# A graph-attention, routed-expert and GCN kernel: 65-element rows in the head products, gates ahead of the second tile's transposes, other counts of idle products

## The diff under test

Each row of the head products has 65 elements instead of 66; the buffers keep their sizes and places (ROOM), and the used part of each lies packed at its start. Five identity products are issued at the beginning (two before, three after the transposes of the edges). The transposes of the attention weights move from the fourth to the sixth counting chunk. The gates of tile 0 are issued ahead of the transposes of tile 1, and ScalarE copies tile 0's transposes before it normalises tile 1. In routing six idle products instead of nine stand before the first expert slot; in the joint 28 instead of 24 stand before the first transposes.

```diff
--- before.py
+++ after.py
@@ -32,7 +32,8 @@
 RING = 8
 SHARES = ((0, 112), (112, P))
 EDGE_SHARES = ((0, 80), (80, EC // 2))
-DP = DH + 2
+DP = DH + 1
+ROOM = DH + 2
 GROUPS = ((0, 4), (4, 7), (7, 10))
 SPREAD = 60.0
 TINY = 1e-35
@@ -158,8 +159,8 @@
             nc.gpsimd.tensor_tensor(x, x, minus_half[:, 0:x.shape[1]], ALU.pow).then_inc(s_ra, 1)
 
         rows = ExitStack()
-        region = sb(rows, "region", [128, NT * H * DP])
-        FT = region[0:P, :].rearrange("p (t h d) -> p t h d", t=NT, h=H)
+        region = sb(rows, "region", [128, NT * H * ROOM])
+        FT = region[0:P, 0:NT * H * DP].rearrange("p (t h d) -> p t h d", t=NT, h=H)
         XI = region[0:P, 0:NT * D].rearrange("p (t d) -> p t d", t=NT)
         gat = ExitStack()
         A12 = sb(gat, "A12", [P, NT, 2 * H])
@@ -176,16 +177,17 @@
         onesr = sb(edge, "onesr", [H, P])
         ones = sb(edge, "ones", [128, 1])
         early = ExitStack()
-        low = sb(early, "low", [128, NT * 6 * DP])
+        low = sb(early, "low", [128, NT * 6 * ROOM])
         ohs_a = sb(early, "ohs_a", [P, 6, N], F16)
-        sb(early, "unused", [128, NT * 6 * DP - 6 * N // 2])
-        zz = sb(early, "zz", [128, 2 * NT * DP + 2 * N])
+        sb(early, "unused", [128, NT * 6 * ROOM - 6 * N // 2])
+        zz = sb(early, "zz", [128, 2 * NT * ROOM + 2 * N])
         early.close()
         heads = ExitStack()
         with ExitStack() as aside:
-            side = sb(aside, "side", [128, NT * 6 * DP])
-        X = sb(heads, "X", [P, 2, NT, 6, DP], F32R)
-        T12 = sb(heads, "T12", [P, 2, NT, DP])
+            side = sb(aside, "side", [128, NT * 6 * ROOM])
+        X = sb(heads, "X", [P, 2, NT * 6 * ROOM], F32R)[:, :, 0:NT * 6 * DP].rearrange(
+            "p b (t k d) -> p b t k d", t=NT, k=6)
+        T12 = sb(heads, "T12", [P, 2, NT * ROOM])[:, :, 0:NT * DP].rearrange("p b (t d) -> p b t d", t=NT)
         a2b = sb(heads, "a2b", [P, 2, N])
         s_xi, s_small, s_gw1 = sem("x_again"), sem("small_in"), sem("gcn_w1_in")
         s_rows = [sem(f"rows_in{t}") for t in range(NT)]
@@ -753,11 +755,18 @@
 
             @block.tensor
             def _(pe):
+                def warm_up(n):
+
+                    for _ in range(n):
+                        nc.tensor.matmul(pf[:, 2, 0:128], ident[:, :], ident[:, :], start=True, stop=True)
+
                 pe.wait_ge(s_ident, 2)
+                warm_up(2)
                 pe.wait_ge(s_ef, 1)
                 for n in range(4):
                     nc.tensor.transpose(pct[0:P, n * 85:n * 85 + 85], edgef[:, n, :],
                                         ident[0:85, 0:85]).then_inc(s_et, 1)
+                warm_up(3)
                 def turn_projections():
 
                     pe.wait_ge(s_w, 6 * 16)
@@ -853,7 +862,7 @@
 
                 for n, (t, c) in enumerate(STEPS):
                     k, at = slot_of(n)
-                    if n == 3:
+                    if n == 5:
                         turn_projections()
                     if n == 9:
                         project_attention()
@@ -908,12 +917,13 @@
                 def gates_of_tiles():
 
                     pe.wait_ge(s_wg, 32)
-                    for t in range(NT):
+                    gates(0)
+                    turn_z(1)
+                    for t in range(1, NT):
                         if t + 1 < NT:
                             turn_z(t + 1)
                         gates(t)
-                        if t:
-                            turn_gates(t - 1)
+                        turn_gates(t - 1)
                     turn_gates(NT - 1)
 
                 def keep_busy(exact, bank, n):
@@ -1077,7 +1087,7 @@
 
                     pe.wait_ge(s_eid, 1)
                     experts = [expert_of(pe, j) for j in range(2)]
-                    keep_busy(exact, O[:, 1, 2, :], 9)
+                    keep_busy(exact, O[:, 1, 2, :], 6)
                     turn_slots(0)
                     first_layer(0)
                     turn_slots(1)
@@ -1132,7 +1142,7 @@
                     pe.wait_ge(s_pjs, KF)
                     pe.wait_ge(s_yc, NS)
                     nc.tensor.transpose(pa[0:NT, 0, 0:P], dinv[:, :], ident[0:P, 0:P]).then_inc(s_drt, 1)
-                    keep_busy(exact, pw[:, 1, 1, :], 24)
+                    keep_busy(exact, pw[:, 1, 1, :], 28)
                     turn_z(0)
                     pe.wait_ge(s_gw1, 48)
                     for t in range(NT):
@@ -1441,8 +1451,8 @@
                         head(2 * q + 1, 1)
                         head(2 * q + 2, 0)
                     head(H - 1, 1, last=True)
+                    copy_zt(0)
                     z_of(1)
-                    copy_zt(0)
                     evict(H - 1, 1, 2)
                     gates_of_tiles()
                     routed()
```

## The program it belongs to

```python
# layer 0, attention over edges, all 12 heads share W (64 x 64)
ft = einsum('nhd,od->nho', layernorm(x), W)
a1, a2 = sum(ft * attn_l), sum(ft * attn_r)
e = leaky_relu(a1[src] + a2[dst], 0.2)
w = exp(e - segment_max(e, dst)[dst])
x = x + relu(segment_sum(w / denom[dst] * ft[src], dst) + einsum('nhd,od->nho', hv, W_res))
# layer 0, four experts, one per node by the gate's argmax
top = argmax(layernorm(x) @ Wg + bg)
x = x + (gelu(z @ W1[top] + b1[top]) @ W2[top] + b2[top])
# layer 1: two GCN convolutions (h = x @ W, normalised sum over edges), then a feed-forward block
```

## The kernel as it stood

| | |
|---|---|
| median of three runs | 1021.78 us (1020.6 to 1023.49) |
| the profiled execution: its own time, and its span | 1026.36 us, 1024.5 us |
| TensorE busy | 989.0 us (97%) |
| VectorE, ScalarE busy | 598.0 us (58%), 312.9 us (31%) |
| chain of waits that ended last | TensorE 89%, VectorE 4%, issue 2% |
| L961 (264 columns) and L958 (132 columns) | 1,200 and 1,080 products, busy 277.5 and 244.1 us |
| window 300 to 500 us | TensorE busy 191.95 us, VectorE 173.08 us |
| granted clock at 449 to 452, 452 to 455, 455 to 457 us | 1.00, 0.72, 0.56 |
| granted clock at 486 to 489, 489 to 492, 492 to 495 us | 0.74, 0.69, 1.00 |
| granted clock at 621 to 624, 624 to 627, 627 to 630 us | 1.00, 0.50, 0.93 |
| nine idle products of routing (L923) | 487.94 to 491.63 us, the first transposes of gathered rows start at 491.47 us |
| GpSimd's second gather, which waits for the first to land | starts at 490.71 us |

### One profiled run, no edit

One profiled execution on the slowest core, in us unless ns is written; L12 is line 12 of the kernel. 1 busy time (PEld: TensorE's weight loads), 2 busy tenths in 40 slices (PEclk: granted clock), 3 DMA queues, 4 the chain that ended last, 5 costly groups with the idle time before them and its releaser, 6 DMA issues.

```text
span 1024.5 us, 15870 instructions
## 1 busy us (share of the span) xinstructions
PE 989.0 (97%) x5707; PEld 799.3 (78%) x5707; DVE 598.0 (58%) x1264; ACT 312.9 (31%) x888; POOL 67.5 (7%) x134
## 2 busy tenths in 40 slices
PE   7999999999999999999899999999999999999997
PEld 5777678999999999986566665667997557888884
DVE  7887799999999999995223237541111112333231
ACT  2444353665565566433111121221111110110100
POOL 2100000000000000132222211000000000000000
PEclk9999999999999999999999999999999999999999
DMA  6000010111111111016772539123001005001101
GB/s 160 2 1 1 1 55 4 48 39 38 38 48 46 52 37 37 13 59 248 219 265 86 185 124 287 46 75 118 1 1 46 1 1 171 26 30 31 31 12 51
DMA packets 40017, 69.99 MB, mean 68 GB/s; under 512 B 21074, under 2 KB 24926, under 8 KB 39448
## 3 DMA queue, kind: packets, MB, share of 16 engines
q1 hardware_dynamic: 37321, 58.85, 18.3%
q0 software_dynamic: 2080, 10.23, 3.0%
q10 hardware_dynamic: 559, 0.16, 0.1%
HBM read 50.10 MB, written 19.12 MB: 68 GB/s over the span
## 4 chain that ended last, share of the span: by engine, by line
PE 89%; DVE 4%; issue 2%; ACT 1%; DMA 1%; POOL 0%; ACTq 0%; DVEq 0%; POOLq 0%; SPq 0%
PE O L961 19%; PE pw L1127 15%; PE pc L831 8%; PE pa L1156 7%; PE O L958 6%; PE pw L1189 6%; PE ph L1052 5%; PE py L1073 5%; PE pa L1201 3%; PE pf L796 3%; PE pw L1215 2%; PE pf L831 2%; PE O L898 1%; PE pct L808 1%; PE pt L1117 1%
## 5 line engine op out<-in xcount | busy, mean ns | idle before, releaser
L961 PE MATMUL O<-X,masks 125*125 125x264 f32 x1200 | 277.5, 331 | 0.0
L958 PE MATMUL O<-X,CSR 125*125 125x132 f32 x1080 | 244.1, 226 | 0.0
L961 PEld LDWEIGHTS O<-X,masks 125*125 125x125 f32 x1200 | 220.1, 186 | 0.1
L1779 DVE SCALAR_TENSOR_TENSOR masks<-a2b,NA,CSR 125x375 fp32r<-125x375 f32 (+1 forms) x360 | 212.1, 649 | 6.3 <-PE O L961 4.8
L958 PEld LDWEIGHTS O<-X,CSR 125*125 125x125 f32 x1080 | 203.3, 188 | 0.0
L2040 DVE SCALAR_TENSOR_TENSOR UL<-pw,dinv,UH 125x768 fp32r<-125x768 f32 x20 | 20.4, 1018 | 109.6 <-ACT UH L1513 109.6
L1127 PE MATMUL pw<-W 128*125 128x384 f32 x240 | 80.8, 494 | 1.0 <-ACT W L1506 1.0
L831 PE MATMUL pc<-ohs_a,ohd 125*125 125x512 f16 x375 | 78.6, 349 | 1.6 <-DVE ohs_a L1589 1.6
L1127 PE MATMUL pw<-region,xr_or_h 128*125 128x384 f32 x240 | 77.6, 486 | 0.0
L1127 PEld LDWEIGHTS pw<-region,xr_or_h 128*125 128x125 f32 x240 | 45.0, 188 | 32.1
L1127 PEld LDWEIGHTS pw<-W 128*125 128x125 f32 x240 | 45.0, 191 | 31.8 <-issue 2.8
(11 more groups left out here) (252 smaller groups left out, 1441.8 us busy)
## 6 DMA issues: line engine op xcount, KB each, us to landing
a2b<-a_rows SPq DMA_DIRECT2D x12, 610.4 KB
W<-in_L_ffn_W SPq DMA_DIRECT2D x4, 1152.0 KB
WM<-in_L_ffn_W SPq DMA_DIRECT2D x4, 1152.0 KB
xr_or_h<-in_x SPq DMA_DIRECT2D x10, 336.0 KB
XH<-in_x SPq DMA_DIRECT2D x12, 280.0 KB
z_rows<-region SPq DMA_DIRECT2D x10, 336.0 KB
region<-y_rows SPq DMA_DIRECT2D x10, 336.0 KB
x_rows<-xr_or_h SPq DMA_DIRECT2D x10, 336.0 KB
```

The costliest lines, as they stand in the source:

```text
L958: nc.tensor.matmul(O[0:P, bank, d - d0, 2 * DP:4 * DP], CSR[:, s, d * P:(d + 1) * P], X[:, buf, s, 4:6, :].rearrange("p k d -> p (k d)"), ...
L961: ins = nc.tensor.matmul(O[0:P, bank, d - d0, 0:4 * DP], kept, X[:, buf, s, 0:4, :].rearrange("p k d -> p (k d)"), start=s == 0, stop=s == ...
L1779: nc.vector.scalar_tensor_tensor(masks[:, s, 0:(d1 - d0) * P], a2b[:, buf, d0 * P:d1 * P], NA1[:, s, bass.ds(h, 1)], CSR[:, s, d0 * P:d1 * ...
```

## Measured

The edit hardly moved the run time (-0.33%).

The changed kernel takes 1019.59 us (median of 17 runs, 1017.89 to 1022.22), the kernel before 1023.81 us (17 runs beside them, 1020.5 to 1024.99). The ratio is 0.9967, with a 95% interval of 0.9958 to 0.9977: faster by 3.4 us, between 2.4 and 4.3 us; the two medians lie 4.2 us apart, near the upper end of that interval. The forecast was 8.0 us less, 1013.8 us, from a median of 1021.78 us.

What follows compares the result with a forecast made beforehand. TensorE was taken to bound the kernel, busy for 989 us of the 1024.5 us span. Terms 2.0 + 2.5 + 1.8 + 0.8 + 0.9 = 8.0 us gave 1013.8 us, range 1009 to 1019 us.

Steps and rivals of the forecast that it cites:

- Beginning: At the kernel's start: two further chunks fill a DMA wait, identity products raise the clock some 5 us earlier; 2.5 us.
- Gates: Between tile 0's and tile 1's transposes: gates fill TensorE's 2.26 us gap and the full clock is kept; 1.8 us.
- Padding column: In the head stage's 1,200 pairs: four columns fewer save 1.7 ns a pair, 2.0 us in all.
- slowdown from rows of odd length: In the heads: odd offsets from 65-element rows might cost 10 ns a pair, 12 us, about 1026 us; slower given 0.04.
- Routing: Before the first expert slot: six idle products instead of nine give back 0.8 us.
- Joint: At the first twelve projection products: four more idle products shrink the lull ahead; even chance of 1.9 us, counted 0.9 us.

## Looking back

### Why the prediction failed in size: the clock fell onto an expert layer, and two terms met another limit

The direction was right, and the time was outside the range: 1013.8 us (1009 to 1019) was forecast and 1019.59 us measured, a gain of 3.4 us (2.4 to 4.3) against 8.0. The main cause of the shortfall is the removal of three idle products in routing. It was to give 0.8 us and cost 1.2 us in the pair of profiles, because the half clock then fell onto the first expert layer (5.61 us in place of 4.13). The gain that is there lies at the beginning (2.1 us) and at the gates (1.8 us) in that pair, and nearly all of it is time at the half clock that fell away, not idle time that was filled; 0.9 us came from the padding column.

**Beginning: right in size, wrong in part of its cause.** The forecast was that two more chunks of counting fill a wait for a DMA, that identity products help to bring the full clock sooner, and that the two together give 2.5 us; 2.07 us was seen. Without the identity products, and with the two extra chunks still ahead of the wait for the attention weights, the heads start at 169.50 us, against 169.49 us in the changed kernel and 171.56 us before. In both, the chunk at about 10.7 us is the first at the full rate (0.69 us). Before, a wait of 0.94 us stood behind the third chunk, and chunks of about 1 us went on past 14 us. So moving the transposes of the attention weights behind two more chunks carries this gain, and it does so through the clock: without the identity products TensorE idles 6.6 us up to its first products with the transposed attention weights (at 15.31 us), as it did before (6.7 us, up to 17.35 us), since waits of 0.30 and 0.67 us came where 0.94 us went. The size varies between executions: a kernel with the order of before started its heads at 170.8 us, as the wait was 0.40 us there.

**Gates: right in size, and the clock did it, not the filled gap.** The forecast was that the first gates fill a wait of 2.26 us and that the full clock is kept: 1.8 us; 1.77 us was seen. But TensorE's idle time in the stage only went from 2.26 to 2.06 us, as two waits of 1.03 us for ScalarE's copies took the place of the one. The rest is the clock: the second tile's transposes took 0.86 us in place of 1.35, and the first gates 1.45 us in place of 2.55. With the old order put back into the changed kernel the stage took 27.52 us in place of 25.95 us, with a wait of 2.26 us and a granted clock of 0.51 behind it.

**Padding column: mechanism half right, size wrong.** The forecast took 1.7 ns off the wide product's step and left the narrow one alone: 2.0 us in all. It had read the two steps as 0.13 and 0.10 us; their means are 124.2 and 106.3 ns. The wide step did shrink, by 1.5 ns (124.2 to 122.6 ns between weight loads, before rounding), but the narrow step grew by 0.8 ns (106.3 to 107.1 ns), and 0.9 us arrived. The stage is steady enough to tell: from the first to the last wide product it took 278.2 us before and 277.2 us in all six profiles with rows of 65. With 66 columns less in the wide product, in a kernel otherwise as before, the two steps level at 109.0 and 109.2 ns. So part of what the wide step loses returns in the narrow one; that the pair nears a floor of about 218 ns, set by the two weight loads together, fits but was not tested with a still narrower product. The failing step was to treat 106 ns as the load's own fixed price. The Trainium skill ("TensorE: Matmul & The Clock Gate", section "LDWEIGHTS (loading the stationary operand)") gives a load as its columns over 1.2, an estimate of 104 ns for 125 columns; the 106 to 109 ns of these traces lie just above it. No slowdown from rows of odd length shows: the whole stage became 0.9 us shorter.

**Routing: wrong, in sign.** The forecast was that six idle products in place of nine give back 0.8 us. Seen in the pair of profiles: 1.2 us lost, 0.3 us earlier to the first expert layer and 1.5 us more in it. Two steps of the forecast failed.

First, it was read from the idle products ending 0.8 us after the gathered rows had landed that three fewer give 0.8 us back. Those nine ran at the half clock in that execution, in 3.69 us; at the full clock nine take 2.36 us and end just as the rows land. And sooner transposes meet the next wait almost at once. VectorE, which copies their result, takes a branch ahead of the copy, starts its next instruction 2.8 us later and then loads four registers. Before, this ended at 491.95 us and the transposes at 492.29 us, so only 0.3 us was to be had; in the changed kernel the loads ended at 487.26 us and the transposes at 486.61 us. The page puts that idle time down to TensorE. With the loads moved behind the first copies the way from the idle products to the first layer fell from 5.35 to 4.77 us. For the pause behind the branch the Trainium skill ("Runtime: NRT & Kernel Launch", section "Instruction fetch mechanics") says that a taken branch to code that is not held already waits for a fetch by DMA. The traces agree as far as they go: in all eight profiles an 8 KB packet of an instruction queue starts about 1.0 us behind this branch, inside the pause (482.95 us in the changed kernel). Which engine it served they do not show, and no run varied the pause.

Second, the idle products were counted as cost only. They also keep the half clock off the work behind them. With six and the waits as in the changed kernel, the first expert layer took 5.61, 5.71, 6.04 and 6.99 us in four profiles of four kernels; with nine it took 4.13 us in all three (before, the changed kernel with nine, and the kernel with the narrower head product). In the kernel before the half clock lay on the nine themselves (0.50 from 487.5 to 490.8 us) and was over when the layer began; in the other two it did not fall there. With nine put back alone, the median was 1018.12 us, five of six runs lay at 1017.8 to 1018.2 us, and four of six had a mean clock of 1.00; the changed kernel's 17 runs spread from 1017.9 to 1022.2 us around 1019.59, and none of them had 1.00. The 95% intervals of the two ratios overlap (0.9938 to 0.9968 and 0.9958 to 0.9977), so it is the traces and the clocks that show this, not the size in the time. Six do not always lose the clock: with the register loads moved, which shortened the idle time ahead of the layer from 1.97 to 1.42 us, the profiled execution kept it. Nor is it always the six that lose it: in the 6.04 us case the clock stood at 0.50 from 483.3 us, and the six started at 484.06 us. This is the largest single piece of the shortfall: 0.8 us forecast and 1.2 us lost, about 2 of the 4.6 us. By the same pair of profiles the padding column is short by 1.1 us and the beginning by 0.4 us; the joint's 0.9 us, if it is no gain, nearly makes up the rest, as an estimate.

**Joint: the even chance was not a gain of the change.** The forecast gave four more idle products 0.9 us, half of the 1.9 us that the half clock cost there; the pair of profiles shows 1.79 us, since before the twelve projection products took 5.80 us at the half clock and after 4.11 us. But with 24 idle products put back alone they took 4.11 us too, and also in the kernel with the narrower head product, which has 24. So the half clock falls there in some executions only, in one of three profiles with 24 idle products. In the five profiles with 28 it never did, too few to tell a small effect from none. Where the clock did not fall, the stage took 12.6 and 12.7 us with 24 idle products and 12.7 to 13.2 us with 28, so the four more seem to cost some 0.3 us. The profile that the forecast was read from was of a long execution, 2.55 us above the median of 17 runs; its half-clock stretches were taken for what every execution pays.

**The baseline.** The forecast's absolute number started from a median of three runs, 1021.78 us. Seventeen runs gave 1023.81 us. That put the forecast 2.0 us too low, more than the 0.6 us by which the measured time lies above the range; the measured gain does not depend on it.

What stays open: how much of the 3.4 us each part brings in the time. The ratios of three kernels that each undo one part (the order of the gates, the identity products, the 28 idle products) are 0.9967 to 0.9969, each with 0.001 to 0.002 either way, and can't be told from the changed kernel's; the terms above rest on the stages in the traces, mostly of one execution of each kernel.

### What to carry to other kernels

Idle products that look too long may be keeping the half clock off the work behind them: before removing any, see what the next engine waits for and what TensorE's next real products would cost at half rate. Filling a gap can pay through the clock even where the idle time hardly changes, so compare both. A half-clock stretch in one profile is not a price of every run; compare the profiled execution with the median, and read several profiles before counting it. A wait that the page puts down to TensorE can belong to the waiting engine's own branch and register loads, which the page does not count as busy.

### What the runs showed of the hardware

- VectorE starts its next instruction 2.8 to 3.0 us after the branch behind the routing code, in all seven profiles where it is a register load, and four register loads then take 2.5 us (484.77 to 487.26 us in the changed kernel, 489.47 to 491.95 us before).
- The weight loads of a pair of 32-bit products do not keep a fixed step of their own: 106 and 124 ns with 132 and 264 columns, 109 and 109 ns with 132 and 198.
- The granted clock falls in single stretches in or just behind a lull, in different places in executions of the same stages; twelve products that take 4.13 us at the full clock then take 5.6 to 7.0 us.
